# x3 rebuilt by transposes, a 16-bit mask and a last key pair in two stores, in a fused low-rank and paged-attention kernel

## The edit

The eight matmuls that made the upright x3 from M leave the query projection; instead x3T is transposed back, two transposes a tile, partly ahead of the batch loop and partly in its first four steps; ScalarE copies two of these tiles out of PSUM, VectorE six. The last key pair becomes two parts of one tile each (five stores). The first two steps of the rotation come ahead of the sum of squares. The distance table of the mask is float16, wrapped by an add instead of a bitwise AND, and the selection matrix comes from DRAM instead of being built by VectorE. The square-root table is loaded one pair earlier, and the layer 0 results get more PSUM banks. 21 instead of 23 gathers are early, and the late ones stand further back.

```diff
-EARLY = 23
-LATE = (1, 1, 2, 1, 2, 1, 1, 0)
+X3_ON_ACT = 2
+K_PARTS = (slice(0, 2), slice(2, 4), slice(4, 6), slice(6, 7), slice(7, 8))
+EARLY = 21
+LATE = (0, 0, 1, 2, 2, 3, 3, 0)
...
-    put("ring", np.concatenate([np.arange(WINDOW), np.arange(T)])[None])
+    put("ring", np.concatenate([np.arange(WINDOW), np.arange(T)])[None] - float(WINDOW))
...
-        ahead = spare[:].bitcast(I32).rearrange("p (i k) -> p i k", i=TILES)
+        ahead = spare[:, 0:TILES * KEYS // 2].bitcast(F16).rearrange("p (i k) -> p i k", i=TILES)
...
-        x1_ps = [bank[i][:, 0:D] for i in (4, 5, 6, 7)]
+        x1_ps = [[bank[i][:, 0:D] for i in two] for two in ((4, 5), (6, 7), (2, 3), (4, 5))]
...
+            sp.dma_start(sel_ints[:], sel).then_inc(s_sel, 16)
...
-            for j in range(TILES // 2):
-                store(j)
+            for part in range(len(K_PARTS)):
+                store(part)
...
-            pool.wait_ge(s_new, 16 * (TILES // 2))
+            pool.wait_ge(s_new, 16 * len(K_PARTS))
...
                 if k == 2:
                     ...
                         nc.scalar.copy(M_sb[rows, :, T * j:T * j + T], M_ps[rows, :, :]).then_inc(a_M, 1)
+                if k == 1:
                     nc.scalar.activation(unread[:], eps[:], ACT.Sqrt)
...
                 nc.scalar.activation(sq[:, j, :], qkv[:, j, 0:QW], ACT.Square).then_inc(a_qsq, 1)
-                act.wait_ge(p_x3, j + 1)
-                nc.scalar.copy(x1[:, j, :], x3_ps[j % 2]).then_inc(a_x3, 1)
...
-            nc.vector.tensor_single_scalar(ahead[:, :, 0:WINDOW], ahead[:, :, 0:WINDOW], WINDOW - 1, ALU.bitwise_and)
-            link(nc.vector.tensor_single_scalar(ahead[:, :, WINDOW:], ahead[:, :, WINDOW:], T - 1, ALU.bitwise_and))
-            nc.vector.tensor_tensor(sel_sb[:].rearrange("p j (g t) -> p j g t", t=T), ...
+            for m, length in enumerate((WINDOW, T)):
+                last = nc.vector.tensor_scalar(behind[:, :, m, :], near_end[:, :, m, :], 0.0, float(length), ALU.is_lt, ALU.mult)
+            link(last)
+            link(nc.vector.tensor_tensor(near_end, near_end, behind, ALU.add))
...
-            for j in range(TILES // 2):
-                k_sums(j)
-                rotate(1, G, j).then_inc(v_k, 1)
+            for part, tiles in enumerate(K_PARTS):
+                dve.wait_ge(a_kv, tiles.stop)
+                rotate(1, G, tiles, part + 1, (0, 1))
+                dve.wait_ge(a_ksq, tiles.stop)
+                square_sums(tiles, G, HH * G).then_inc(v_ksum, 1)
+                rotate(1, G, tiles, part + 1, (2, 3)).then_inc(v_k, 1)
...
+            def x3_out(i):
+                dve.wait_ge(p_x3, i + 1)
+                nc.vector.tensor_copy(x1[:, i, :], x3_ps[i % 2]).then_inc(v_x3, 1)
...
-                if k >= 2:
-                    pe.wait_ge(a_x1, 2 * (k - 1))
+                if k == 3:
+                    pe.wait_ge(a_x1, 2)
...
-                nc.tensor.matmul(x3_ps[i % 2], M_sb[:, i, :], x1[:, i, :], start=True, stop=True).then_inc(p_x3, 1)
+                for c in range(C):
+                    last = nc.tensor.transpose(x3_ps[i % 2][:, P * c:P * c + P], x3T[:, i, c, :], cv("ident"))
+                last.then_inc(p_x3, 1)
...
             queries_in(0)
+            x3_in(0)
+            x3_in(1)
             new_keys_in(0)
+            x3_in(2)
             step_in(-2)
+            x3_in(3)
...
                 if n < B + 2:
                     step_in(n)
+                if n + 4 < TILES:
+                    x3_in(n + 4)
```

More of the change, by code:

```diff
@@ L115, in constants, with selections @@
     return c
+def selections():
+    p, m = np.arange(P)[:, None, None], np.arange(P)[None, None]
+    j = np.arange(BT)[None, :, None]
+    rows = np.where((p % T == m % T) & (p // T == j), np.float32(MASKED), np.float32(0.0)).astype(np.float32)
+    return (rows.view(np.uint32) >> 16).astype(np.uint16).reshape(P, BT * P).view(np.int32)
 def free(ap, *dims):
@@ L124, in dram, with cond_resid_kernel @@
     return bass.AP(tensor=ap.tensor, offset=ap.offset, ap=[list(d) for d in dims])
-def cond_resid_kernel(nc, ints, const, low, xT, WbT, W1T, W2, WqkvT, WoT, cache,
+def cond_resid_kernel(nc, ints, const, low, xT, WbT, W1T, W2, WqkvT, WoT, cache, sel,
                       new_rows, w1_rows, w2_rows, out):
@@ L149, in cond_resid_kernel @@
         Wo_sb = sb("Wo_sb", [P, HH, D])
-        sel_sb = sb("sel_sb", [P, BT, P], BF16)
+        sel_ints = sb("sel_ints", [P, BT * P // 2], I32)
+        sel_sb = sel_ints[:].bitcast(BF16).rearrange("p (j m) -> p j m", j=BT)
         bad = sb("bad", [P, TILES, KEYS], BF16)
         spare = sb("spare", [P, TILES * KEYS])
-        ahead = spare[:].bitcast(I32).rearrange("p (i k) -> p i k", i=TILES)
-        last_bad = sb("last_bad", [P, TILES])
+        ahead = spare[:, 0:TILES * KEYS // 2].bitcast(F16).rearrange("p (i k) -> p i k", i=TILES)
+        last_bad = sb("last_bad", [P, TILES], F16)
+        wrapped = sb("wrapped", [P, TILES * 2 * BLOCK], F16)
         shifted = sb("shifted", [P, TILES])
@@ L248, in cond_resid_kernel @@
         s_w1g, s_w2g, s_w1d, s_w2d, s_w1o, s_w2o = map(sem, ("s_w1g", "s_w2g", "s_w1d", "s_w2d", "s_w1o", "s_w2o"))
-        s_new = sem("s_new")
+        s_new, s_sel = sem("s_new"), sem("s_sel")
         s_hist = [sem(f"s_hist{b}") for b in range(B)]
@@ L260, in cond_resid_kernel @@
             "v_look", "v_idx", "v_patch", "v_wb", "v_zm", "v_scale", "v_mask"))
-        v_ksum, v_k, v_qsum, v_q, v_max, v_kn, v_qbd, v_new, v_ptn, v_rdiag, v_rsum, v_o, v_res = map(sem, (
-            "v_ksum", "v_k", "v_qsum", "v_q", "v_max", "v_kn", "v_qbd", "v_new", "v_ptn", "v_rdiag", "v_rsum", "v_o", "v_res"))
+        v_x3, v_ksum, v_k, v_qsum, v_q, v_max, v_kn, v_qbd, v_new, v_ptn, v_rdiag, v_rsum, v_o, v_res = map(sem, (
+            "v_x3", "v_ksum", "v_k", "v_qsum", "v_q", "v_max", "v_kn", "v_qbd", "v_new", "v_ptn", "v_rdiag", "v_rsum", "v_o", "v_res"))
         a_w1, a_w2, a_AW, a_C, a_x1, a_M, a_x3T, a_x3, a_kv, a_ksq, a_kroot, a_qraw, a_qsq, a_qroot, a_sin = map(sem, (
@@ L276, in cond_resid_kernel @@
         z_ps = bank[3]
-        x1_ps = [bank[i][:, 0:D] for i in (4, 5, 6, 7)]
+        x1_ps = [[bank[i][:, 0:D] for i in two] for two in ((4, 5), (6, 7), (2, 3), (4, 5))]
         M_ps = bank[1][:, 0:TILES * T].rearrange("p (i c) -> p i c", c=T)
-        x3T_ps = [bank[3][:, 0:D].rearrange("p (c n) -> p c n", c=C), bank[4][:, 0:D].rearrange("p (c n) -> p c n", c=C)]
-        x3_ps = [bank[3][:, 0:D], bank[4][:, 0:D]]
+        x3T_ps = [bank[i][:, 0:D].rearrange("p (c n) -> p c n", c=C) for i in (3, 2)]
+        x3_ps = [bank[5][:, 0:D], bank[6][:, 0:D]]
         kv_ps = [bank[i][:, 0:2 * KW] for i in (5, 6, 7)]
@@ L312, in _, with store @@
                 sp.dma_start(own, rows.rearrange("(n j) (k c) -> (j k) n c", j=BT, k=T)).then_inc(done, 16)
+            sp.dma_start(sel_ints[:], sel).then_inc(s_sel, 16)
             sp.dma_start(Wo_sb[:], WoT.rearrange("p (h n) -> p h n", h=HH)).then_inc(s_wo, 16)
             new_tiles = new_rows[0:TOK].rearrange("(i p) n -> p i n", p=P)
[L316 to L319, removed]
-            for j in range(TILES // 2):
-                store(j)
+            def store(part):
+                tiles = K_PARTS[part]
+                sp.wait_ge(v_k, part + 1)
+                sp.wait_ge(a_kv, tiles.stop)
+                sp.dma_start(new_tiles[:, tiles, :], qkv[:, tiles, QW:]).then_inc(s_new, 16)
+            for part in range(len(K_PARTS)):
+                store(part)
             for i in range(TILES):
@@ L390, in _ @@
                     act.wait_ge(p_x1, 2 * k + half + 1)
-                    nc.scalar.copy(x1[:, k + PAIRS * half, :], x1_ps[2 * (k % 2) + half]).then_inc(a_x1, 1)
+                    nc.scalar.copy(x1[:, k + PAIRS * half, :], x1_ps[k][half]).then_inc(a_x1, 1)
                 if k == 2:
@@ L397, in _, with k_root @@
                         nc.scalar.copy(M_sb[rows, :, T * j:T * j + T], M_ps[rows, :, :]).then_inc(a_M, 1)
+                if k == 1:
                     nc.scalar.activation(unread[:], eps[:], ACT.Sqrt)
-            def k_root(j):
-                act.wait_ge(v_ksum, j + 1)
-                nc.scalar.activation(root[:, 2 * j:2 * j + 2, HH * G:HEADS], ssum[:, 2 * j:2 * j + 2, HH * G:HEADS],
+            def k_root(part):
+                tiles = K_PARTS[part]
+                act.wait_ge(v_ksum, part + 1)
+                nc.scalar.activation(root[:, tiles, HH * G:HEADS], ssum[:, tiles, HH * G:HEADS],
                                      ACT.Sqrt, scale=1.0 / HD, bias=eps[:, 0:1]).then_inc(a_kroot, 1)
@@ L416, in _ @@
                         k_root(j // 2 - 1)
+            k_root(3)
             def q_root(j):
@@ L424, in _ @@
                 nc.scalar.copy(qkv[:, j, 0:QW], q_ps[j % 3]).then_inc(a_qraw, 1)
-                if j == 0:
-                    k_root(TILES // 2 - 1)
                 act.wait_ge(a_qraw, j + 1)
                 nc.scalar.activation(sq[:, j, :], qkv[:, j, 0:QW], ACT.Square).then_inc(a_qsq, 1)
```

(95 more changed lines are left out.)

## The computation

```python
x = x + base(x) + lora(x, adapter_idx)            # layer 0
x = x + einsum('bct,bcd->bdt', x, w1[subject])     # layer 1: tokens mixed
x = x + einsum('bct,bcd->bdt', x, w2[condition])   # layer 2; its result is x3
q, k, v = x3 @ Wq.T, x3 @ Wk.T, x3 @ Wv.T          # layer 3: 8 query heads, 4 key heads of 32
q, k = rope(rms(q), pos), rope(rms(k), pos)        # pos = kv_lens + token
k_blocks = k_blocks.at[blk, :, off, :].set(k)      # new keys and values go into the pages,
v_blocks = v_blocks.at[blk, :, off, :].set(v)      # which several batches can share
allowed = (kpos <= pos) & (kpos > pos - 128)
p = softmax(where(allowed, q @ k_all.T * SCALE, -inf))
x = x3 + (p @ v_all) @ Wo.T
```

## Where the time went without the edit

| | |
|---|---|
| time, median of 3 runs | 126.71 us (126.37 to 126.76) |
| profiled execution: time, span | 126.35 us, 124.4 us |
| TensorE busy | 110.4 us (89%) |
| VectorE busy | 91.7 us (74%) |
| ScalarE busy | 84.0 us (67%) |
| GpSimd busy | 79.0 us (64%) |
| mean granted TensorE clock | 0.985 |
| chain that ended last | PE 34%, POOL 31%, issue 15%, DMA 8%, DVE 5%, ACT 4% |

### Profiler output for the unedited kernel

How to read it: one execution, slowest core, us unless ns; L and a number is a source line. 1 busy time by engine, 2 the same in 40 slices (tenths; PEclk the granted TensorE clock), 3 DMA queues, 4 the chain that set the end, 5 groups by cost and what they waited for, 6 DMA issues and landing times.

```text
span 124.4 us, 2880 instructions
## 1 busy us (share of the span) xinstructions
PE 110.4 (89%) x924; PEld 81.4 (65%) x924; DVE 91.7 (74%) x259; ACT 84.0 (67%) x291; POOL 79.0 (64%) x80
## 2 busy tenths in 40 slices
PE   6999999799999975969579699999899996999971
PEld 3455667499888844857367576686686874877550
DVE  6599999999899994255477878588987665665751
ACT  4018235957799889488497496786968984987520
POOL 8557887787783777878878878778778778000000
PEclk9999999999999998599999999999999999999999
DMA  4998695333677100312203104032031051010102
GB/s 96 423 410 269 181 213 159 99 105 96 189 215 232 43 3 19 106 28 56 55 19 96 36 11 133 12 95 84 10 89 48 5 130 32 5 42 8 42 0 84
DMA packets 9135, 12.38 MB, mean 100 GB/s; under 512 B 4483, under 2 KB 6666, under 8 KB 8993
## 3 DMA queue, kind: packets, MB, share of 16 engines
q0 software_dynamic: 3552, 6.12, 18.4%
q1 hardware_dynamic: 5136, 3.97, 10.1%
q10 hardware_dynamic: 432, 2.11, 4.6%
HBM read 13.42 MB, written 2.36 MB: 127 GB/s over the span
## 4 chain that ended last, share of the span: by engine, by line
PE 34%; POOL 31%; issue 15%; DMA 8%; DVE 5%; ACT 4%; POOLq 1%
POOL hist L353 21%; POOL hist L342 6%; PE bank L798 5%; PE bank L824 5%; POOL qkv L348 5%; PE bank L887 4%; DMA qkv<-new_rows,patch_idx 3%; PE bank L1015 3%; DMA hist<-cache,hist_idx 2%; PE bank L959 2%; DMA new_rows<-qkv 2%; PE bank L872 2%; PE bank L998 2%; PE bank L942 2%; PE bank L812 2%
## 5 line engine op out<-in xcount | busy, mean ns | idle before, releaser
L353 POOL DMA_INDIRECT hist<-new_rows,patch_idx x32 | 32.9, 1027 | 9.8 <-issue 9.4
L342 POOL DMA_INDIRECT hist<-cache,hist_idx x32 | 32.2, 1006 | 10.8 <-issue 9.4
L454 ACT ACTIVATE early<-bank,negmax 128x160 f32<-128x160 f32 x64 | 24.7, 390 | 11.6 <-DVE negmax L713 11.2
L713 DVE TENSOR_REDUCE negmax<-bank 128x2 f32<-128x320 f32 x32 | 15.7, 489 | 16.3 <-PE bank L959 15.3
L959 PE MATMUL bank<-early,qbd 128*128 128x160 f32 x128 | 23.7, 309 | 0.0
L959 PEld LDWEIGHTS bank<-early,qbd 128*128 128x128 f32 x128 | 20.4, 201 | 0.7
L444 ACT COPY early<-bank 128x384 f32<-128x384 f32 (+2 forms) x36 | 15.8, 442 | 3.7 <-PE bank L942 3.6
L454 ACT ACTIVATION_READ_ACCUMULATOR early<-bank,negmax 128x1 f32 x64 | 12.6, 197 | 0.0
L957 PE MATMUL bank<-bad,sel_sb 128*128 128x320 bf16 x32 | 10.1, 316 | 2.6 <-DVE early L706 1.6
L942 PE MATMUL bank<-cst,early 128*128 128x128 f32 x64 | 12.3, 273 | 0.0
L348 POOL DMA_INDIRECT qkv<-new_rows,patch_idx x8 | 8.9, 1118 | 4.4 <-DMA new_rows<-qkv 2.2
(11 more groups left out here) (147 smaller groups left out, 220.2 us busy)
## 6 DMA issues: line engine op xcount, KB each, us to landing
early<-xT ACTq DMA_DIRECT2D x1, 1024.0 KB, 7.1
new_rows<-qkv SPq DMA_DIRECT2D x4, 256.0 KB, 2.8
out<-junk SPq DMA_DIRECT2D x8, 128.0 KB
low_sb<-low SPq DMA_DIRECT2D x2, 320.0 KB, 7.1
cst<-const ACTq DMA_DIRECT2D x1, 525.5 KB, 3.9
hist<-cache,hist_idx POOLq DMA_INDIRECT x32, 3.0
Wqkv_sb<-WqkvT ACTq DMA_DIRECT2D x1, 512.0 KB, 3.6
hist<-new_rows,patch_idx POOLq DMA_INDIRECT x32, 2.5
```

The costliest lines, as they stand in the source:

```text
L342: nc.gpsimd.indirect_dma_start(hist[:, b, :], None, cache, bass.IndirectOffsetOnAxis(ap=hist_idx[:, b:b + 1].bitcast(U32), axis=0)).then_i ...
L353: nc.gpsimd.indirect_dma_start(hist[:, b, :], None, new_rows, bass.IndirectOffsetOnAxis(ap=patch_idx[:, b:b + 1].bitcast(U32), axis=0), bo ...
L454: nc.scalar.activation(Pr[:, n % 8, h, :], S_ps[n % 2][:, h, :], ACT.Exp, bias=negmax[:, n % 4, h:h + 1], accum_out=esum[:, g % 2, HH * j ...
L713: nc.vector.tensor_reduce(negmax[:, n % 4, :], S_ps[n % 2], AX_X, ALU.max, negate=True).then_inc(v_max, 1)
```

## Forecast, written ahead of the run

GpSimd's list of indirect DMAs was taken to set the end: -0.5 us for an earlier restart, +2.5 for two gathers behind it, -1.1 for hiccups and landing, sum +0.9 us, giving 127.6 us, between 125.5 and 129.0.

## Measured

Slower: a run takes 1.6% more time than it did.

The changed kernel takes 128.33 us (median of 4 runs, 127.90 to 129.11), the kernel before 126.54 us on the same chip: a ratio of 1.0159, 95% interval 1.0118 to 1.0200. The change makes the kernel slower by 1.8 us.

What follows compares the result with a forecast made beforehand.

Steps and rivals of the forecast that it cites:

- GpSimd's list of indirect DMAs sets the end: From key stores to last patches: after restarting at 40.91 us, GpSimd issues 44 DMAs, 58.87 us, before tile 7's own rows.
- freed TensorE time only makes it wait for patches: Query projection and batch loop: less TensorE and ScalarE work and earlier batches only make TensorE wait for patches; no size given.
- the last store's chain gains 0.9 us for the key projection, loses 0.7 us to the split and gains 0.3 us in landing: Before GpSimd's restart: these three terms bring the restart about 0.5 us earlier, near 40.4 us.
- the estimate of the two tiles: VectorE's last key pair as two single tiles: 3.0 us, since the small operations do not halve; 0.7 us given back.
- two gathers cost 2.5 us behind the restart: GpSimd's list: two gathers move behind the restart at 1.25 us each (0.95 and 0.30 of issue).
- 1.1 us comes off for irregular slots of the list and for the long landing of the last tile's own rows: End of GpSimd's list: 1.1 us less allowed for hiccups in the 1.34 us slot pitch and the 4.28 us landing.
- The other side: Key store lands 2.5 us earlier through shorter mask and freed TensorE, gathers cost nothing: about 125.5 us; faster had chance 0.35.

## Looking back

### Why the prediction was right, and what was mis-sized

The forecast was 127.6 us, 0.9 us slower, with 0.50 on slower; the kernel became 1.8 us slower, 128.33 us, inside the range. The mechanism was the one forecast; two terms of its sum were too favourable.

The main cause, outright: the change takes two gathers of cache rows out of GpSimd's time before it waits for the last key store and puts them behind that wait, while the store does not land sooner. GpSimd's idle time before its restart grows from 2.23 to 4.58 us, its list behind the restart from 44 to 46 DMAs ahead of the last tile's own rows, and those and the last patches come 2.47 us later. (A tile's own rows are its new keys and values, fetched back from DRAM; a patch writes new rows over the gathered cache rows of one batch; TensorE waits for both.) With the old numbers, 23 early and nine late, put back alone, the changed kernel was at a ratio of 1.000 (0.9947 to 1.0053); with the new numbers alone, the old kernel was at 1.0166 (1.0076 to 1.0256), against 1.0159 for the whole change. The number counts, not the order: 23 early with the nine late ones set far back gave 1.002 (0.9981 to 1.0059), and 21 early with the eleven late ones set to the front 1.024 (1.0175 to 1.0306).

- That GpSimd's list of indirect DMAs sets the end: right for the change. That a GpSimd line is short says little of it: the request for the last tile's own rows is busy for 0.95 us in either trace, and TensorE takes the rows up 4.32 us behind its start before the change and 2.83 us in the changed kernel. The Trainium skill ("Perfetto Trace Analysis", section "DMA Instruction — SWDGE (GPSIMD)") says that such a line ends when the descriptors are generated, not when the data has moved; the traces agree, with 0.95 us beside 2.83 to 4.32 us.
- That freed TensorE time only makes it wait for patches: right, though much of it was lost sooner. The query matmuls now run without the x3 matmuls between them, but TensorE then waits 2.41 us for ScalarE's copies of the queries, which in ScalarE's program order stand behind a square root that waits 1.17 us for VectorE's sums. The first scores start at 47.27 us in place of 47.70. In the loop the waits for own rows and patches grow from 5.5 to 6.7 us.
- That the last store's chain gains 0.9 us for the key projection, loses 0.7 us to the split and gains 0.3 us in landing: this is the first term that was mis-sized. The projection's results were copied out 0.64 us (first tile) to 0.45 us (last tile) sooner, and VectorE began the last keys 0.56 us sooner. The two single tiles took 3.41 us where 2.30 had been needed and 3.0 was estimated, and the store landed in 1.70 us, 0.60 us less. Sum -0.05 us instead of -0.5. Of the 0.41 us by which the estimate of the two tiles fell short, 0.34 us is idle time: each single tile waits 0.17 us for its own square root on ScalarE. The change also moved the sum of squares behind the first two steps of the rotation, so that less work is left to run beside the root: two of the two-tile pairs now wait 0.20 and 0.30 us for theirs, and none did before. With the two last tiles joined again, in the new order of steps, they took 2.32 us with no such wait and GpSimd restarted 0.92 us sooner. Nor is the quicker landing the half size alone: the same single-tile store took 2.67 us in the changed kernel with only the old numbers of gathers put back, where the last gather was issued 0.57 us ahead of it instead of 3.1.
- That two gathers cost 2.5 us behind the restart: right; the list took 61.39 us instead of 58.87, 2.52 more. One execution is a loose measure of it: 44 DMAs took 57.25 to 59.27 us in the three kernels traced with nine late gathers, 46 took 60.39 to 61.39 us in the four with eleven.
- That 1.1 us comes off for irregular slots of the list and for the long landing of the last tile's own rows: too generous, and the second term that was mis-sized. The slots stayed as long, 1.33 us on average against 1.34. The landing did shorten, from 4.32 to 2.83 us, so the own rows were used only 0.98 us later. But the prediction took these rows for the last thing waited for. The patch of batch 29, two requests behind them, is asked for at 104.82 us instead of 102.35 and used at 108.27 instead of 106.36, 1.91 us later, which is the whole growth of the span. By these numbers it had some 0.56 us of slack before (2.47 less 1.91), and a faster landing of the own rows does nothing for it. With the terms as they were, -0.05 for the restart, +2.52 for the list and -0.56 of slack, the forecast's sum of +0.9 becomes +1.91 us; the slack is worked out from that growth and is no separate check.
- The other side, 125.5 us if the store lands 2.5 us sooner: it did not land sooner, 40.11 us against 40.16. The shorter mask saved 0.8 us of VectorE (2.60 us in place of 3.40), but the chain of the last keys runs through the key projection, ScalarE's copies and VectorE's work on the pair before them, not through the mask.

With 24 gathers early and eight late in the changed kernel the ratio was 0.999 (0.9938 to 1.0042), not distinguishable from 23. TensorE's last wait for a landing then ends at 78.41 us, some 44 us before the end, so past that point fewer late gathers have nothing left to shorten. The rest of the change, x3 by transposes, the mask and the split, is worth nothing that these runs can measure, in either direction: with the old numbers of gathers the changed kernel stayed at a ratio of 1.000, with an interval of some 0.7 us to either side.

### What to carry to other kernels

When an engine works through a list of requests of fixed cost, moving requests from idle time before a wait to behind it is paid nearly in full (here two at 1.25 us each came to 2.5 us in the list and 1.9 us at the end), unless what it waits for comes sooner by as much; read the landing time before and after first. When a landing gets faster, follow the next requests in the same list too: the end moved by the second patch behind the own rows (1.91 us), not by the rows themselves (0.98 us). Halving a last piece to store it sooner can fail where its steps do not halve: here 2.30 us became 3.41, with products of 0.41 us becoming two of 0.28 each and a wait of 0.17 us for a square root in each half.

### Hardware behaviour that was not expected

- The large compare of the mask took 1.22 us with float16 tables and 1.23 us with int32, for the same 1,024 elements a partition. The Trainium skill ("VectorE: DVE Perf Modes", section "What auto-detection actually checks") asks for 16-bit tensors all with a step of 1 or -1 for the double rate; one operand here is repeated along the free axis with a step of 0, so the traces agree with it. The mask's add, 16-bit with a step of 1 throughout, took 0.29 us for 256 elements a partition, where float32 products of that size took 0.42 us. That the step of 0 is the reason is not shown, since no run makes this compare without it. The lines are from the timelines of VectorE, first the compare before:

```profile
26.28 1.23 DVE L628 TENSOR_TENSOR bad<-spare,last_bad 128x1024 bf16<-128x1024 int32 x1
```

and then, after the change, the add, the compare and such a product:

```profile
26.08 0.29 DVE L650 TENSOR_TENSOR spare<-spare,wrapped 128x256 f16<-128x256 f16 x1
26.41 1.22 DVE L651 TENSOR_TENSOR bad<-spare,last_bad 128x1024 bf16<-128x1024 f16 x1
...
27.75 0.42 DVE L664 TENSOR_TENSOR same<-qkv,rot_same 128x256 f32<-128x256 f32 x1
```

- Where the last store is of a single tile, it landed in 1.70 us in the two kernels with 21 early gathers, where GpSimd's last gather is issued over 3 us ahead of it, and in 2.54 to 2.73 us in the three with 23 or 24, where that gather is issued within 0.6 us of it. A store twice as large took 2.30 us in the kernel before, with the last gather issued 0.13 us ahead, and 2.13 and 2.12 us in the two others with 21 early gathers, so the half size alone does not make the store quick. The five kernels with the small store differ in nothing but the numbers of early and late gathers, so its landing follows these; that gathers in flight are what slows it is likely, not shown. The chains show the two large stores with 21 early gathers (old kernel, then changed kernel with the last keys in one pair):

```profile
37.98 2.13 DMA new_rows<-qkv
```

```profile
37.08 2.12 DMA new_rows<-qkv
```

and the small ones with 24 early gathers and with 23 and the late ones far back:

```profile
38.70 2.73 DMA new_rows<-qkv
```

```profile
38.44 2.54 DMA new_rows<-qkv
```

- The last tile's own rows, a transfer of the same size each time, took from 2.70 us (last keys in one pair) to 4.88 us (late gathers in front) to be taken up where TensorE waited for them. What sets this was not tried.
